# A recommendation tower: Gram matrices kept on the partitions of their column group, and packed by four times as many transfers

## The edit

A half tile of Gram matrices is copied by one instruction over all 128 partitions, with each group left on its own 32 partitions; `gram` shrinks to 27x64 a partition. Each triple is then packed by four transfers, one for each group, 36 a pair. The samples of a pair are laid out by group, and the ids are reordered to match. Since the rows between the groups' 27 are copied too, the banks of `gram_ps` are set to zero once. The small tables no longer pass through `gram` and `staged` but through a buffer `landing` for four tables; tables five to eight are loaded as its slots come free. The ids of a tile are staged four tiles deep, two tiles at a time.

```diff
+LANE = PAIR // NQUAD
+TILE_LANE = P // NQUAD
+SLOTS = 4
...
-    PACKED = 16 * len(TRIPLES)
+    PACKED = 16 * NQUAD * len(TRIPLES)
...
+        landing = sb("landing", [P, LANDING, VCHUNKS, P])
...
-        gram = sb("gram", [P, F, PAIR])
...
-        z = sb("z", [P, CHUNKS, PAIR])
+        gram = sb("gram", [P, F, LANE])
+        gram_of_tile = gram[:].rearrange("p f s -> p (f s)").rearrange("p (t f s) -> p t f s", t=2, f=F)
+        z = sb("z", [P, NQUAD, CHUNKS, LANE])
...
-        def move_gram_half(engine, copy, moved, i, p, h, quads):
+        def move_gram_half(engine, copy, moved, i, p, h, partitions=slice(0, P), last=False):
 
             engine.wait_ge(gram_done, HALVES * (2 * i + p) + h + 1)
-            for c in quads:
-                s = P * p + (h * NQUAD + c) * PER_QUAD
-                ins = copy(gram[0:F, :, s:s + PER_QUAD],
-                           gram_ps[h][QUAD * c:QUAD * c + F, :, :].rearrange("f s g -> f g s"))
-            ins.then_inc(moved, 1)
+            if last:
+                to = gram_of_tile[partitions, p, :, PER_QUAD * h:PER_QUAD * (h + 1)]
+            else:
+                at = TILE_LANE * p + PER_QUAD * h
+                to = gram[partitions, :, at:at + PER_QUAD]
+            copy(to,
+                 gram_ps[h][partitions].rearrange("f s g -> f g s")).then_inc(moved, 1)
...
+        def pack_triple(engine, triple, packed, tile=None):
+            f, g, row, n = triple
+            for c in range(NQUAD):
+                if tile is None:
+                    to, of = z[row:row + n, c], gram[QUAD * c + g:QUAD * c + g + n, f:f + CHUNKS, :]
+                else:
+                    to = z_of_tile[row:row + n, tile, c]
+                    of = gram_of_tile[QUAD * c + g:QUAD * c + g + n, tile, f:f + CHUNKS, :]
+                engine.dma_start(to, of).then_inc(packed, 16)
+
         def pack_last(engine, queue):
 
             engine.wait_ge(h1_done, M1 * LAST)
             engine.wait_ge(last_moved, 2 * HALVES)
-            for f, g, row, n in LAST_PACKS[queue]:
-                engine.dma_start(z[row:row + n, :, P:PAIR], gram[g:g + n, f:f + CHUNKS, P:PAIR]
-                                 ).then_inc(last_packed[queue], 16)
+            for triple in LAST_PACKS[queue]:
+                pack_triple(engine, triple, last_packed[queue], 1)
...
             for n in range(SET):
                 load_wide(0, n, True)
-                load_small(sp, len(FIRST_BY_ACT) + n)
+                if LANDING_BY_ACT + n < LANDING:
+                    load_small(sp, LANDING_BY_ACT + n)
...
             for n in range(SET, NL):
+                sp.wait_ge(low_cast, n - LANDING + 1)
+                load_small(sp, n)
                 load_wide(0, n, True)
...
-            def pack(j, moved, at=0, width=PAIR, b=None, first=False):
+            def pack(j, moved, tile=None, b=None, first=False):
...
                 sp.wait_ge(gram_moved, HALVES * moved)
-                for f, g, row, n in TRIPLES:
-                    sp.dma_start(z[row:row + n, :, at:at + width],
-                                 gram[g:g + n, f:f + CHUNKS, at:at + width]).then_inc(z_packed, 16)
+                for triple in TRIPLES:
+                    pack_triple(sp, triple, z_packed, tile)
...
-            pack(LAST, TILES - 1, 0, P)
+            pack(LAST, TILES - 1, 0)
             pack_last(sp, "sp")
...
+            for h in range(HALVES):
+                dve.memset(gram_ps[h][:], 0.0).then_inc(banks_zero, 1)
...
-            for n in (*FIRST_BY_ACT, *LATER_BY_ACT):
+            for n in range(LANDING_BY_ACT):
                 load_small(act, n)
```

More of the change, by code:

```diff
@@ L90, in tower @@
     HALF_CHUNKS = VCHUNKS // 2
[L91 to L94, removed]
-    PACKED = 16 * len(TRIPLES)
+    LANDING = 4
+    assert VCHUNKS % 2 == 0 and LANDING <= SET
+    PACKED = 16 * NQUAD * len(TRIPLES)
     with ExitStack() as ctx:
@@ L105, in tower @@
         ids_all = sb("ids_all", [P, TILES, NUM_TABLES], I32)
-        ids_now = [sb(f"ids_now{p}", [P, NUM_TABLES], I32) for p in range(2)]
+        ids_now = sb("ids_now", [P, SLOTS, NUM_TABLES], I32)
         rows = [sb(f"rows{p}", [P, len(GATHERED), P]) for p in range(2)]
@@ L115, in tower @@
         parts = sb("parts", [P, NL, PARTS, VCHUNKS, P], F32R)
+        landing = sb("landing", [P, LANDING, VCHUNKS, P])
         staged = sb("staged", [P, NL, WIDE])
         bottom = [sb(f"bottom{b}", [P, PAIR]) for b in range(2)]
-        gram = sb("gram", [P, F, PAIR])
[L120 to L128, removed]
-        z = sb("z", [P, CHUNKS, PAIR])
+        gram = sb("gram", [P, F, LANE])
+        gram_of_tile = gram[:].rearrange("p f s -> p (f s)").rearrange("p (t f s) -> p t f s", t=2, f=F)
+        z = sb("z", [P, NQUAD, CHUNKS, LANE])
+        z_of_tile = z[:].rearrange("p c k s -> p (c k s)").rearrange("p (t c k s) -> p t c k s", t=2, c=NQUAD, k=CHUNKS)
         w1 = sb("w1", [P, CHUNKS + 1, H1])
@@ L151, in tower @@
         identity_ready = sem("identity_ready")
-        first_ids_loaded = [sem(f"first_ids_loaded{t}") for t in range(2)]
+        first_ids_loaded = sem("first_ids_loaded")
+        banks_zero = sem("banks_zero")
         ids_staged = sem("ids_staged")
@@ L185, in tower, with table @@
         LAST = NPAIR_TILES - 1
-        FIRST_BY_ACT = range(2)
-        LATER_BY_ACT = range(2 + SET, NL)
+        LANDING_BY_ACT = 2
+        def table(n):
+            return landing[0:VROWS, n % LANDING]
         AHEAD = 2
@@ L199, in tower, with lanes @@
         block = ctx.enter_context(nc.Block())
-        def move_gram_half(engine, copy, moved, i, p, h, quads):
+        def lanes(x, p):
+            return x.rearrange("k (c s) -> k c s", c=NQUAD)[:, :, TILE_LANE * p:TILE_LANE * (p + 1)]
+        def move_gram_half(engine, copy, moved, i, p, h, partitions=slice(0, P), last=False):
             engine.wait_ge(gram_done, HALVES * (2 * i + p) + h + 1)
-            for c in quads:
-                s = P * p + (h * NQUAD + c) * PER_QUAD
-                ins = copy(gram[0:F, :, s:s + PER_QUAD],
-                           gram_ps[h][QUAD * c:QUAD * c + F, :, :].rearrange("f s g -> f g s"))
-            ins.then_inc(moved, 1)
+            if last:
[5 more added lines that the diff above has]
+                 gram_ps[h][partitions].rearrange("f s g -> f g s")).then_inc(moved, 1)
         def place_group(engine, copy, i, p, g):
@@ L222, in pack_last @@
             engine.wait_ge(last_moved, 2 * HALVES)
-            for f, g, row, n in LAST_PACKS[queue]:
-                engine.dma_start(z[row:row + n, :, P:PAIR], gram[g:g + n, f:f + CHUNKS, P:PAIR]
-                                 ).then_inc(last_packed[queue], 16)
+            for triple in LAST_PACKS[queue]:
+                pack_triple(engine, triple, last_packed[queue], 1)
         def load_small(engine, n):
-            engine.dma_start(small(n), tables[LOOKED_UP[n] - 1].rearrange("(p c) d -> p c d", p=VROWS)).then_inc(small_loaded[n], 16)
+            engine.dma_start(table(n), tables[LOOKED_UP[n] - 1].rearrange("(p c) d -> p c d", p=VROWS)).then_inc(small_loaded[n], 16)
         @block.sync
@@ L243, in load_bottom @@
                 sp.dma_start(bottom[b][:], bottomT[:, bass.ds(PAIR * i, PAIR)]).then_inc(bottom_loaded, 16)
[L245 to L249, removed]
+            sp.dma_start(ids_now[:], ids[0:SLOTS * P, :].rearrange("(t p) f -> p t f", p=P)
+                         ).then_inc(first_ids_loaded, 16)
             for n in range(SET):
                 load_wide(0, n, True)
-                load_small(sp, len(FIRST_BY_ACT) + n)
+                if LANDING_BY_ACT + n < LANDING:
+                    load_small(sp, LANDING_BY_ACT + n)
             sp.dma_start(ids_all[:], ids.rearrange("(t p) f -> p t f", p=P)).then_inc(ids_loaded, 16)
@@ L307, in _, with gather @@
             pool.memset(w1[:, 0:CHUNKS, :], 0.0).then_inc(w1_zero, 1)
-            def gather(i, p, first):
-                if not first:
+            def gather(i, p, slot, first=False):
+                if first:
+                    pool.wait_ge(first_ids_loaded, 16)
+                else:
                     pool.wait_ge(group_turned, NG * (2 * i + p - 1))
-                    pool.wait_ge(ids_staged, 2 * i + p - 1)
-                else:
-                    pool.wait_ge(first_ids_loaded[p], 16)
                 pool.sem_inc(tile_begun, 1)
@@ L320, in gather @@
                             rows[p][:, GATHERED.index(f), :], None, tables[f - 1],
-                            bass.IndirectOffsetOnAxis(ap=ids_now[p][:, f - 1:f], axis=0),
+                            bass.IndirectOffsetOnAxis(ap=ids_now[:, slot, f - 1:f], axis=0),
                         ).then_inc(gathered[p][g], 16)
             for p in range(2):
[L325 to L328, removed]
+                gather(0, p, p, True)
+            for p in range(2):
+                gather(1, p, 2 + p)
+            with pool.Fori(1, NPAIR_TILES // 2) as d:
+                for e in range(2):
```

(69 more changed lines are left out.)

## What the kernel has to compute

```python
e = jnp.stack([tbl_0[ids[:, 0]], ..., tbl_25[ids[:, 25]]], axis=1)
all_emb = jnp.concatenate([bottom_output[:, None, :], e], axis=1)
gram = jnp.einsum('bfd,bgd->bfg', all_emb, all_emb)
z = gram[:, _TRIU_I, _TRIU_J]                    # triu_indices(27, k=1)
h = jnp.concatenate([z, bottom_output], axis=1)  # 2048 x 479
h = jnp.maximum(h @ W_top1 + b_top1, 0.0)        # 512
h = jnp.maximum(h @ W_top2 + b_top2, 0.0)        # 256
y = h @ W_top3                                   # 1
```

## Where the time went without the edit

| | before |
|---|---|
| median of the runs | 415.74 us |
| profiled execution: time, span | 416.37 us, 414.6 us |
| TensorE matmul busy | 329.6 us (80%), granted clock 0.938 in the mean |
| VectorE busy | 231.3 us (56%) |
| ScalarE busy | 152.8 us (37%), 63.4 us of it copies from `gram_ps` |
| GpSimd busy | 280.4 us (68%), 276.5 us of it gathers |
| idle time of TensorE before lookups, until the low part is made / until a one-hot matrix is there | 31.5 / 19.9 us |
| chain that ended last | TensorE 56%, VectorE 24%, issue 8%, transfers 6%, ScalarE 4% |

### Its profile

One profiled execution on the slowest core, in us unless ns is written; L12 is line 12 of the kernel. 1 busy time (PEld: TensorE's weight loads), 2 busy tenths in 40 slices (PEclk: granted clock), 3 DMA queues, 4 the chain that ended last, 5 costly groups with the idle time before them and its releaser, 6 DMA issues.

```text
span 414.6 us, 12536 instructions
## 1 busy us (share of the span) xinstructions
PE 329.6 (80%) x5364; PEld 258.3 (62%) x5364; DVE 231.3 (56%) x375; ACT 152.8 (37%) x264; POOL 280.4 (68%) x299
## 2 busy tenths in 40 slices
PE   0328777679799978978899979688899879857987
PEld 0216545557587756766687657476687658636876
DVE  1638999708917891379637861639547861230220
ACT  2113322456042615425152525134153425351433
POOL 5777767776077777777777777777677777777110
PEclk9977999869999999989999999979999999976989
DMA  6455754522322253223522262223522322232110
GB/s 148 164 176 173 192 145 126 125 59 62 105 73 65 64 151 90 63 61 87 155 57 69 70 174 60 67 54 95 145 57 64 75 74 54 67 85 65 35 23 3
DMA packets 30487, 38.08 MB, mean 92 GB/s; under 512 B 8954, under 2 KB 23457, under 8 KB 30436
## 3 DMA queue, kind: packets, MB, share of 16 engines
q0 software_dynamic: 9312, 18.94, 17.8%
q1 hardware_dynamic: 19626, 15.77, 14.3%
q10 hardware_dynamic: 1498, 2.58, 1.8%
HBM read 34.17 MB, written 0.01 MB: 82 GB/s over the span
## 4 chain that ended last, share of the span: by engine, by line
PE 56%; DVE 24%; issue 8%; DMA 6%; ACT 4%; SPq 1%; DVEq 0%; ACTq 0%
DVE onehot L463 19%; PE looked_ps L342 15%; PE gram_ps L368 14%; PE mlp_ps L400 13%; PE mlp_ps L412 7%; DMA ids_wide<-ids_looked 6%; PE turned L354 6%; ACT embT L544 3%; DVE embT L216 3%; DVE parts L481 2%; PE mlp_ps L420 2%; ACT staged L537 1%; ACT gram L206 0%; SPq L228 0%; ACT embT L216 0%
## 5 line engine op out<-in xcount | busy, mean ns | idle before, releaser
L319 POOL DMA_INDIRECT rows<-tbl,ids_now x288 | 276.5, 960 | 106.7 <-issue 89.6
L463 DVE TENSOR_SCALAR onehot<-ids_wide,row_number 128x513 fp32r<-128x513 int32 x256 | 172.7, 740 | 53.4 <-PE looked_ps L342 34.9
L342 PE MATMUL looked_ps<-onehot,parts 125*128 125x512 f32 x512 | 145.9, 432 | 52.4 <-DVE parts L481 31.5
L342 PEld LDWEIGHTS looked_ps<-onehot,parts 125*128 125x128 f32 x512 | 99.2, 204 | 85.8 <-DVE onehot L463 29.9
L216 DVE COPY embT<-turned 128x512 f32<-128x512 f32 (+2 forms) x84 | 49.0, 590 | 106.0 <-PE turned L354 105.8
L206 ACT COPY gram<-gram_ps 27x432 f32<-27x432 f32 x124 | 63.4, 511 | 72.8 <-PE gram_ps L368 71.7
L368 PE MATMUL gram_ps<-embT 128*27 128x27 f32 x4096 | 58.0, 199 | 27.6 <-issue 17.0
L368 PEld LDWEIGHTS gram_ps<-embT 128*27 128x27 f32 x4096 | 48.4, 110 | 42.9 <-issue 36.7
L537 ACT COPY staged<-looked_ps 128x512 f32<-128x512 f32 x32 | 18.6, 587 | 98.1 <-PE looked_ps L342 82.4
L400 PE MATMUL mlp_ps<-z,w 126*128 126x256 f32 (+1 forms) x216 | 50.5, 372 | 0.4 <-ACT y L593 0.4
L354 PE MATMUL turned<-identity,rows 128*128 128x128 f32 x288 | 47.9, 280 | 2.4 <-issue 1.8
(11 more groups left out here) (20 smaller groups left out, 45.3 us busy)
## 6 DMA issues: line engine op xcount, KB each, us to landing
ids_wide<-ids_looked SPq DMA_DIRECT2D x32, 256.5 KB, 4.7
rows<-tbl,ids_now POOLq DMA_INDIRECT x288, 2.6
gram<-tbl SPq DMA_DIRECT2D x4, 500.0 KB
bottom<-bottomT SPq DMA_DIRECT2D x8, 128.0 KB, 2.4
gram<-tbl ACTq DMA_DIRECT2D x2, 500.0 KB
staged<-tbl ACTq DMA_DIRECT2D x2, 500.0 KB
z<-gram SPq DMA_DIRECT2D x7, 78.0 KB
w<-W ACTq DMA_DIRECT2D x1, 512.0 KB
```

The source lines that it names most:

```text
L319: pool.indirect_dma_start(rows[p][:, GATHERED.index(f), :], None, tables[f - 1], bass.IndirectOffsetOnAxis(ap=ids_now[p][:, f - 1:f], axis=0),
L342: mm = pe.matmul(looked_ps[n % 2][:], parts[0:VROWS, n, part, HALF_CHUNKS * half + c, :], onehot[half][0:VROWS, c, 0:WIDE], start=(half == ...
L463: ins = dve.tensor_scalar(onehot[half][:, c, :], ids_wide[:, n % SET, :, 0:RUN], row_number[:, k:k + 1], None, ALU.is_equal)
```

## Forecast, written ahead of the run

The prediction took TensorE to set the time, with SyncE's in-order packing issues behind it deciding the change. Its terms summed as 416 + 59 + 23 - 7 = 491 us, lowered to 480 us, range 416 to 510.

## Timing with the edit

Run time went up by 25.2%.

The changed kernel takes 518.77 us (median of four runs, 517.91 to 519.72) against 415.71 us before (now four runs): the ratio is 1.252, with a 95% interval of 1.247 to 1.258. The profiled span is 517.7 us instead of 414.6 us, 103.1 us more. TensorE's granted clock is 0.858 in the mean instead of 0.938.

A forecast was written before the change was run, and what follows sets the result against it.

The forecast's parts named there:

- gain at the start: Start: four tables rather than eight are loaded at once, so the second wide load should land 7 us or so earlier.
- The mechanism: TensorE sets the time; behind it SyncE's queue issues packing transfers in order, so the cost of one issue decides.
- the price of one issue: Packing on SyncE's queue: one issue taken as 0.65 us, so 36 a pair make 23.4 us.
- the lower end of the durations of before: SyncE's packing issues before took 617 to 1037 ns; short ones were said to lie near the lower end.
- the 60 issues at the end: Last pair, after the network frees z: SyncE issues 36 and then 24 more, taking 39 us.
- The sum of the prediction: Whole kernel: 416 + 59 + 23 - 7 = 491 us.
- if the shorter pattern is cheaper: Packing issues: somewhat less time than the 491 us sum if so, hence 480 us.
- 59 us: Middle pairs: networks start 7.2 us late in four pairs and 10 us late in three, about 59 us in all.
- 23 us: End: issues, 2.3 us to land and 8.3 us of network reach 437.4 us instead of 414.6, 23 us more.
- 2.3 us: Packing, in the pairs and at the end: time counted for transfers to land after the issues.
- The way to the other side: Packing at 0.39 us an issue takes 14 us, nearly hides in the middle; about 413 us; chance of faster 0.14.

## Looking back

### Why the prediction had the side right and the size wrong

**The main cause.** SyncE's queue issues the packing transfers of a pair one behind the other, and 36 issues take 25.9 us where nine took 7.1 us. The network can't start until the last has landed, so TensorE waits 100.1 us for packed data in the changed kernel; before, its matmuls had no such wait. Cutting the nine transfers of the kernel before into 36, with the same bytes and nothing else changed, gave 533.95 us; issuing only nine of the 36 in the changed kernel, with a quarter of the data, gave 404.31 us. The measured loss, 103 us of 415.7 us, is this cost less a gain at the start.

**The mechanism held.** The prediction said that the queue's issues decide, that packing would outgrow the time hidden behind the lookups in each pair and at the end, and that the start would gain. All three are in the trace, and so is the forecast of slower.

**The step that failed: the price of one issue.** It was taken as 0.65 us, because short transfers were said to lie near the lower end of the durations of before. They didn't: the cheapest of the nine before were those with 23 and 17 rows of the triangle (0.62 us each), while the one with two rows took 0.64 to 1.04 us. Size gave no discount at all: with the same rows and a quarter of the bytes, the transfers with 26, 17 and 2 rows took 0.87, 0.62 and 0.64 us, as before. From one start to the next an issue of the changed kernel takes 25.87 / 36 = 0.72 us, of which about 0.04 us is the gap between two issues; before it was 7.08 / 9 = 0.79 us. Over seven pairs the error is 7 x 2.5 = 17 us, and over the 60 issues at the end 44.0 - 39 = 5 us more. The sum of the prediction was 491 us; the further discount to 480 us, "if the shorter pattern is cheaper", went the wrong way, and with it the upper bound of 510 us fell below the measured 518.77 us.

**A term that was left out: the clock.** TensorE idles before each network, and the first block of the network then runs at a granted clock of 0.50 to 0.57, for all or most of it the level of 1.2 GHz: 3.78 us instead of 1.73 us in the third pair, and in the last network 6.75 us for a first layer that took 3.81 us before. The first layer's matmuls are busy for 61.8 + 23.4 us instead of 50.5 + 20.5 us, 14 us more in all. So a wait was worth more than its own length. From the first packing to the network of the seventh pair the changed kernel lost 84 us where 59 us were forecast, and from there to the end 30 us where 23 us were. Two smaller terms stand on the other side: a transfer landed 1.6 us after its issue where 2.3 us were counted, in eight places, and the start gained 4 us more than forecast. With all of them the sum is an estimate of 491 + 17 + 5 + 14 - 6 - 4 = 517 us, close to the measured time.

**The gain at the start was right in kind.** Forecast were 7 us; the first packing starts 10.8 us earlier. With the table loads put later and nothing else changed, the kernel before took 407.08 us instead of 415.62 us.

**The way to the other side didn't happen.** It set an issue at 0.39 us, the price of the weight loads from HBM, and gave about 413 us, where its own terms add up to 414 to 415 us. On SyncE's queue the shortest packing transfer of the changed kernel took 0.56 us. A price read from transfers of another kind was no bound for these; nor was it firm for its own kind, as the same 26 weight loads took 10.07 us before and 17.16 us in the changed kernel.

**What the fewer copies were worth.** ScalarE's busy time fell from 152.8 us to 106.0 us, but it was not what the network waited for. With packing out of the way (nine transfers a pair) the changed kernel took 404.31 us, 2.8 us below the kernel that only loads its tables later; so as far as these runs show, the copies and all else that is left of the change brought about 3 us. That is no firm figure: the first of the two was run once, and seven runs of the kernel before spread over 5.8 us.

### What to carry to other kernels

Count the issues on a queue before the bytes: cutting a transfer in four costs four issues, and if they are in order ahead of a wait, their sum is the latency, however small the pieces. Take the price of one issue from transfers of the same kind (same memories, same queue, same number of rows), and leave no discount for size unless the rows show one. Where a wait in front of TensorE grows to several microseconds, look up what the granted clock does behind it and add that to the sum.

### What the runs showed of the hardware that was not expected

The price of an issue didn't follow the bytes: with a quarter of them and the same rows of the triangle, the transfers with 26, 17 and 2 rows took 0.87, 0.62 and 0.64 us, as before. It didn't follow the number of rows in order either. From the chain of waits of the changed kernel, the third transfer of the four with 26 rows, of those with 23, 20, 17, 14, 11, 8 and 5 rows, and of those with 2 rows:

```profile
200.15 0.75 SPq L231
...
203.00 0.56 SPq L231
...
205.78 0.72 SPq L231
...
208.57 0.56 SPq L231
...
211.43 0.76 SPq L231
...
214.60 0.73 SPq L231
...
217.55 0.62 SPq L231
...
220.38 0.67 SPq L231
...
223.12 0.57 SPq L231
```

Two rows cost 0.57 us and 26 rows 0.75 us, but 23 and 17 rows cost 0.56 us, less than 11 rows with 0.73 us. The Trainium skill, DMA: Bandwidth & Descriptors, section "Why a DMA increments its semaphore by 16 and not by 1", states that a transfer is spread over the largest number of engines, up to 16, that divides the slowest dimension of both sides. By that rule, as an estimate, these rows go to 13, 1, 10, 1, 14, 11, 8, 5 and 2 engines. The trace agrees with an order by this number in the main, as the cheapest issues are those on one or two engines and the dearest those on 13 and 14; but eight engines cost 0.62 us and five 0.67 us. No run varied that number alone, so it stays a reading.

The price did fall a little with repetition. With nine issues a pair in the changed kernel one took 0.75 us, with 36 it takes 0.72 us: of four transfers of the same shape in a row, the first takes what it took alone and the later ones less, as these first and fourth with 17 rows:

```profile
207.29 0.62 SPq L231
...
209.18 0.56 SPq L231
```

The Trainium skill, DMA: Bandwidth & Descriptors, section "Issuing engines are not separate DMA queues", says that the time to initiate a transfer is "usually small relative to the DMA itself". Here the measurement decides otherwise: 0.72 us for an issue beside 1.6 us from issue to landing, and with 36 in a row 25.9 us of issues.
